# Powers of the whole rows ahead of the adding scatters, whole rows normed on two engines, the seventh expert's finished rows ahead of the eighth's preparation

**Trace summary.** How to read it: one execution, slowest core, us unless ns; L and a number is a source line. 1 busy time by engine, 2 the same in 40 slices (tenths; PEclk the granted TensorE clock), 3 DMA queues, 4 the chain that set the end, 5 groups by cost and what they waited for, 6 DMA issues and landing times. The chain is left out here.

```text
span 2678.6 us, 50407 instructions
## 1 busy us (share of the span) xinstructions
PE 2564.4 (96%) x16600; PEld 2364.2 (88%) x16600; DVE 2376.2 (89%) x3459; ACT 2207.0 (82%) x4934; POOL 2189.3 (82%) x2270
## 2 busy tenths in 40 slices
PE   7999999999999999999999999999999988899997
PEld 6899999999999999999999999999999987677775
DVE  6999999999999999999999999999999998412245
ACT  5999999999999999999999999999999994211122
POOL 4898888889888888989888888989888896654546
PEclk9999999999999999999999999999999999699999
DMA  3222222222222222222222222222222222443464
GB/s 98 63 75 80 78 82 76 80 76 80 75 80 79 77 80 79 77 80 75 79 79 81 77 78 77 75 80 78 80 76 83 70 78 58 136 100 69 109 209 145
DMA packets 147569, 228.26 MB, mean 85 GB/s; under 512 B 39660, under 2 KB 85612, under 8 KB 146156
## 3 DMA queue, kind: packets, MB, share of 16 engines
q1 hardware_dynamic: 124228, 189.22, 24.2%
q0 software_dynamic: 11040, 15.15, 3.0%
q10 hardware_dynamic: 12040, 20.67, 2.3%
HBM read 190.85 MB, written 34.10 MB: 84 GB/s over the span
## 5 line engine op out<-in xcount | busy, mean ns | idle before, releaser
L1065 POOL TENSOR_TENSOR H<-H,CB 128x640 f32<-128x640 f32 (+1 forms) x824 | 1206.0, 1478 | 122.8 <-DVE H L808 120.9
L808 DVE TENSOR_TENSOR_SCAN H<-DA,PM 128x704 f32<-128x704 f32 (+1 forms) x824 | 1297.4, 1595 | 0.0
L521 ACT ACTIVATE DA<-DT,SM 128x160 f32<-128x160 f32 (+1 forms) x3200 | 1068.9, 422 | 1.5 <-POOL DT L956 0.3
L1101 PE MATMUL YB<-H,ID 128*128 128x160 f32 (+1 forms) x6592 | 1032.5, 308 | 0.2 <-POOL H L1065 0.2
L1101 PEld LDWEIGHTS YB<-H,ID 128*128 128x128 f32 x6592 | 971.2, 190 | 16.4 <-issue 11.2
L776 DVE TENSOR_TENSOR PM<-PM,BB 128x640 f32<-128x640 f32 (+1 forms) x824 | 667.4, 810 | 0.2
L530 ACT ACTIVATE DA<-DA 128x2560 f32<-128x2560 f32 x204 | 473.1, 2320 | 1.7
L973 POOL TENSOR_TENSOR FC<-SN,HALF 128x4 f32<-128x4 f32 x206 | 232.4, 1128 | 38.7 <-DVE SN L815 34.7
L1114 PE MATMUL PAZ<-XN,RB 128*128 128x160 f32 x1648 | 249.6, 305 | 7.8 <-POOL XN L940 4.4
L1124 PEld LDWEIGHTS PAZ<-XB,CD 128*128 128x128 f32 x1664 | 237.5, 188 | 16.8
L1124 PE MATMUL PAZ<-XB,CD 128*128 128x160 f32 x1664 | 243.1, 297 | 0.0
(11 more groups left out here) (205 smaller groups left out, 2968.0 us busy)
## 6 DMA issues: line engine op xcount, KB each, us to landing
BB<-Bd SPq DMA_DIRECT2D x208, 320.0 KB, 3.4
CB<-Cd SPq DMA_DIRECT2D x206, 320.0 KB, 3.4
W<-in_w ACTq DMA_DIRECT2D x16, 1024.0 KB, 8.1
XT<-in_xT SPq DMA_DIRECT2D x52, 160.0 KB, 2.2
XR<-in_xp SPq DMA_DIRECT2D x208, 40.0 KB
X2d<-VV SPq DMA_DIRECT2D x208, 40.0 KB
YA<-VV SPq DMA_DIRECT2D x208, 40.0 KB
XFB<-YA SPq DMA_DIRECT2D x6, 1024.0 KB, 11.9
```

The lines of the kernel that those rows point to most:

```text
L521: eng.activation(DA[:, c0:c0 + k1, :, a, m, 1:11].rearrange("p c b t -> p b c t"), DT[:, j % 2, a].rearrange("p b (c t) -> p b c t", c=2)[ ...
L808: eng.tensor_tensor_scan(H[:, q % 3, u, 0:n], decays(c, g)[:, u], DBX(u)[:, 0:n], 0.0, ALU.mult, ALU.add).then_inc(s_scan, 1)
L1065: eng.tensor_tensor(h, h, cb, ALU.mult).then_inc(s_hc, 1)
L1101: mm = eng.matmul(yv, ID[:], hv[:, :, :, n, 0:w], start=False, stop=n == 15)
```

**Starting point.**

| what | before |
|---|---|
| time, median of three | 2680.76 us |
| time of the profiled execution | 2680.78 us |
| its span in the profile | 2678.6 us |
| busy over the span: PE, DVE, ACT, POOL | 96%, 89%, 82%, 82% |
| the eight blocks of YA loaded | issued from 2582.13, the last landed at 2607.79 us |
| the seventh expert's adding scatters (six, in pairs) | start at 2608.99, 2617.32, 2627.33 us |
| the eighth expert's rows gathered (`kept_rows(1)`) | 2638.64 to 2646.34 us |
| the last six results of TensorE | 2643.46 to 2664.42 us |
| last scatter of the output | starts at 2670.75 us |

**Reference program.**

```python
def _L0_ffn_ref(x, w_router, w1, b1, w2, b2):      # x: 8 x 1024 rows of 256, E = 8 experts, K = 2
    probs = jax.nn.softmax(xf @ w_router, axis=-1)
    gate, eidx = jax.lax.top_k(probs, K)
    ...
    expert_in = jnp.zeros((E, C, Ds)).at[e_flat, p_flat].add(contrib)        # C = 768 slots
    h = jax.nn.relu(jnp.einsum('ecd,edh->ech', expert_in, w1) + b1[:, None, :])
    expert_out = jnp.einsum('ech,eho->eco', h, w2) + b2[:, None, :]
    tok = expert_out[e_flat, p_flat].reshape(N, K, -1)
    y = jnp.sum(tok * gate[..., None], axis=1)
x = _layernorm(x + _L0_attn_ref(x, ...))      # a state-space layer: some 2260 us of the time
x = _layernorm(x + _L0_ffn_ref(x, ...))
```

**Modification.**

`shares` gives ScalarE 7 of each block's 8 rows and VectorE 1, GpSimd none (before: 6, 1 and 1 for the first five blocks, 5, 2 and 1 for the last three). GpSimd raises the first five blocks' variances ahead of the seventh expert's six scatters, and the last three one after each pair of scatters. VectorE norms the seventh expert's slots before it adds the eighth's bias term, where it did so after.

```diff
--- before.py
+++ after.py
@@ -1425,7 +1425,7 @@
             return bank(3 + 22 * (E - 1) + 16 + i)
 
         def shares(b):
-            return (6, 7) if b < 5 else (5, 7)
+            return (7, 7)
 
         def done(b, part):
             return sum((shares(n)[0], shares(n)[1] - shares(n)[0], 8 - shares(n)[1])[part] for n in range(b + 1))
@@ -1443,7 +1443,6 @@
                 ja, jp = shares(b)
                 eng.wait_ge(s_x3a, done(b, 0))
                 eng.dma_start(o[:, 0:ja], rows(b)[:, 0:ja]).then_inc(s_out, 16)
-                eng.wait_ge(s_x3p, done(b, 1))
                 eng.wait_ge(s_x3v, done(b, 2))
                 eng.dma_start(o[:, ja:8], rows(b)[:, ja:8]).then_inc(s_out, 16)
             eng.wait_ge(s_out, 32 * B)
@@ -1685,13 +1684,13 @@
                         for k in range(7 + 3 * c, min(10 + 3 * c, 14)):
                             part(k)
 
+            eng.wait_ge(s_vp, B + 1)
+            slot_normed(0, 6)
             eng.wait_ge(s_v[1], 96)
             eng.wait_ge(s_gg[(E - 1) % 3], 96 * ((E - 1) // 3 + 1))
             for i in range(6):
                 eng.scalar_tensor_tensor(V[:, 1, i], B2[:, E - 1], GG[:, 42 + i, E - 1:E], V[:, 1, i],
                                          ALU.mult, ALU.add).then_inc(s_vs, 1)
-            eng.wait_ge(s_vp, B + 1)
-            slot_normed(0, 6)
             for i in range(6):
                 eng.wait_ge(s_y, 3 * (E - 1) + i + 1)
                 eng.wait_ge(s_vs, 4 + i)
@@ -1753,13 +1752,6 @@
                 eng.wait_ge(s_va, b + 1)
                 eng.tensor_tensor(SD[:, b], SD[:, b], HALF[:], ALU.pow).then_inc(s_vp, 1)
 
-            def normed(b):
-                x = rows(b)
-                eng.wait_ge(s_nm, b + 1)
-                for j in range(*shares(b)):
-                    eng.tensor_scalar(x[:, j], x[:, j], SD[:, b, j:j + 1], NM[:, b, j:j + 1],
-                                      ALU.mult, ALU.add).then_inc(s_x3p, 1)
-
             def kept_rows(k):
                 for n in range(3):
                     eng.wait_ge(s_yo[n], 32 * (E - 2 + k))
@@ -1786,10 +1778,8 @@
                 gates(e + 2)
                 if e == E - 2:
                     kept_rows(0)
-                    row_scale(0)
-                    row_scale(1)
-                    normed(0)
-                    row_scale(2)
+                    for b in range(5):
+                        row_scale(b)
                     eng.wait_ge(s_v[0], 96)
                     for b in range(B):
                         eng.wait_ge(s_xf[b], 16)
@@ -1805,18 +1795,8 @@
                                 ap=IG[:, 1, 2 * i + h:2 * i + h + 1].bitcast(U32), axis=0),
                             in_=YS[:, i % 3, h], in_offset=None, bounds_check=B * LP - 1, oob_is_err=False,
                             compute_op=ALU.add).then_inc(s_yo[i % 3], 16)
-                    if e == E - 2 and c < 2:
-                        normed(c + 1)
-                        row_scale(c + 3)
-                    if e == E - 2 and c == 1:
-                        normed(3)
-                        row_scale(5)
-            normed(4)
-            row_scale(6)
-            normed(5)
-            row_scale(7)
-            normed(6)
-            normed(7)
+                    if e == E - 2:
+                        row_scale(5 + c)
             kept_rows(1)
             slot_scale(0, 6)
             eng.wait_ge(s_idx, 13)
```

**Estimate beforehand.** The prediction took TensorE's last expert and the slot work behind it to bound the end: 5.4 us from earlier results plus 2.6 us from the vanished backlog, 8.0 in all, gave 2672.8 us, 8 in 10 between 2670.0 and 2677.0.

**Effect.** New time over old: 0.9973, so close to no change.

The kernel after takes 2673.49 us (median of nine runs, 2671.88 to 2674.54) against 2680.76 us (nine runs, 2678.78 to 2681.76): a ratio of 0.9973, 95% interval 0.9963 to 0.9983, or 7.3 us. The profiled execution took 2674.54 us and its span is 2672.7 us.

What follows compares the result with a forecast made beforehand.

Steps and rivals of the forecast that it cites:

- TensorE was said to set the end: In the last 75 us, TensorE's last expert and the short slot work behind it set the end, not other engines' throughput.
- 5.4 us from TensorE's earlier results: Eighth expert's last results on TensorE start at about 2638.1 instead of 2643.46 us, 5.4 us sooner.
- TensorE's stops: TensorE's waits of 2.04 and 2.80 us, from VectorE's biases waiting for GpSimd's late powers, were to go.
- ScalarE's 19 us: ScalarE becomes the limit from about 2618.7: YS, blocks 4 to 7 at 7 rows, eight HT, in all 19 us.
- its 11 further rows: ScalarE's 11 more rows (5.6 us) were said to be already in its 19 us sum.
- The backlog's 2.6 us: Between TensorE's end and the last scatter's start, 6.3 us shrinks to about 3.7 without backlog, giving 2.6 us more.
- The 3.7 us: Time from TensorE's end to the last scatter's start once the backlog is gone, about 3.7 us.
- The gather 8 us earlier: GpSimd's gather of the eighth expert's rows comes about 8 us earlier, as GpSimd norms nothing and sends last scatters sooner.
- nobody waits for the first adding scatters: GpSimd's first scatters start some 3.5 us later, at no cost because nobody waits for them.
- The slower way: Last blocks' biases stay late and ScalarE's 11 more rows push the last HT out, ending near 2684 us; slower: chance 0.04.

Runs made afterwards that it cites:

- the gather sooner: The kernel after with block 6's power moved behind the last pair of adding scatters instead of ahead of it; 2671.72 us, ratio to before 0.9966.

**Why the prediction was right, and where it was wrong.**

**The main cause.** The kernel is 7.3 us faster because GpSimd's serial chain to the last scatter of the output starts sooner: the gather of the eighth expert's rows came 17.57 us behind TensorE's start on that expert instead of 23.80, 6.2 us sooner, and from gather to last scatter it took 31.22 instead of 32.11 us, 0.9 less. In that second part lies VectorE's new order: with the order alone put back, the last scatter came 1.2 us later. Together they are the 7.1 us by which the tail shrank. Of the 6.2 us, 3.9 come from the last pair of adding scatters, which starts 8.60 instead of 12.49 us behind TensorE's start, and 2.3 from the time between that pair and the gather, in which GpSimd no longer norms rows. With one power moved behind that pair in the changed kernel, the gather came a further 2.28 us sooner and the end 1.92, TensorE untouched; with half of TensorE's last work left out, its last result came 10.4 us sooner and the end did not move at all.

**The total held.** Forecast were 2672.8 us and a range of 2670.0 to 2677.0; measured 2673.49. In part that was luck, as the path was the wrong one.

**The failed step: TensorE was said to set the end.** The forecast counted 5.4 us from TensorE's earlier results. Leaving out half of that last work in the changed kernel left the last scatter at 48.80 us (48.79 with all of it). TensorE's gain was needed without being the cause: with the results held back 7 us in the changed kernel, to where they were before, it took 2677.42 us, 3.9 more. The sum came out near because both chains hung on the same late powers and moved by similar amounts, GpSimd's gather by 6.2 us and TensorE's last result by 6.6 us.

**TensorE's stops** of 2.04 and 2.80 us were said to go, and went, but they were undercounted: its last result came 6.6 us sooner (49.58 to 43.02), not 5.4. Behind the stops the clock was reduced, which had cost another 1.9 us: 12.28 us for 32 instructions that take 10.40 at full clock. The forecast had priced the stops alone. That page of the Trainium skill called "TensorE: Matmul & The Clock Gate" says, under "What's actually happening", that the clock has two levels, 1.2 and 2.4 GHz, set by how busy TensorE has been; the granted clock of 0.50 behind the stops and 1.00 without them agree.

**ScalarE's 19 us** of work between the seventh expert's last result and its own last piece of the hidden layer (HT) held: from 2619.61 to 2638.01 are 18.4 us, and the results waited 1.23 us for it. The forecast said that its 11 further rows are in that sum; only 7 of them are, as blocks 4 to 7 went from 21 rows to 28, and the other 4 were normed ahead of it. All this was off the path to the end.

**The backlog's 2.6 us**, said to vanish between TensorE's end and the last scatter, was mis-sized: it gave 0.6. The last scatter starts 5.77 us behind TensorE's end instead of 6.33. The 3.7 us said of a chain without backlog is nearly right as a bound: 3.85 and 3.86 us were measured in the two runs in which TensorE did set the end (one power moved behind the last adding scatters, and the results held back). In the changed kernel GpSimd is never that free.

**The gather 8 us earlier** was 6.2. Two things stand in its way that the forecast had not counted. It now waits for the last adding scatter to land, 6.17 us from that scatter's start. And the forecast said that nobody waits for the first adding scatters, which start 3.5 us later. They started 3.6 us later, and the others stood in line behind them: the last pair's rows were ready at 2620.52, and GpSimd, working without a break, began the pair at 2624.63.

**The parts do not add up singly.** The row shares alone took 2679.88 us against 2680.64 (no difference within the interval), the powers alone 2677.65 (an interval that just reaches no difference), both without VectorE's new order 2674.87, all three 2673.49. With the shares alone the late powers remain, ScalarE's added rows end at 2642.79 and the last gather's landing takes 6.26 us instead of 2.70, beside their transfer. With the powers alone GpSimd's rows delay the gather and the last bias, and a stop of 3.35 us ahead of the results brings half clock again. Each takes away what the other leaves standing.

**The slower way** that the forecast named (the last blocks' biases stay late, and ScalarE's further rows push the hidden layer out) did not occur, because the waits at the biases of 4.05 and 3.43 us went to none and only the last block's bias still waited, 1.09 us. The shares alone are near that case: the time did not rise, and the stretch to the last scatter was 0.7 us longer in its one trace.

**What to carry to other kernels.**

When a tail has two chains that feed the last instruction, write both down as sums and take the later one: a stop on the busiest engine is worth nothing at the end unless its chain is the later, yet it caps what the other can bring. Small work that another engine stands waiting for (a power of 128x8 at 1.6 us) belongs ahead of an engine's long serial issues, but no more of it than is waited for, as all that follows in that queue moves back. Bulk work is best kept off the engine that issues the last gathers. A gather that waits for a scatter's landing gains only as much as that scatter moves, so look at what stands just ahead of it: moving one 1.6 us power behind the last pair of scatters brought a further 1.9 us in the trace and 1.8 in the median.

**What the runs showed that was not expected.**

- In the kernel before, stops of 2.04 and 2.80 us, with 1.56 us of work between them, were followed by a granted clock of 0.50. With the row shares alone, stops of 0.99 and 3.29 us were too, and 32 instructions took 13.42 us instead of 10.40. With the powers alone, one stop of 3.35 us behind 20.80 us of unbroken work was followed by 0.50 and by 22.64 us for results that take 20.96 otherwise. A stop of 1.23 us in the kernel after was followed by 1.00.
- A VectorE instruction of 128x8 with two SBUF inputs took 1.57 us beside GpSimd's rows in one trace and 0.27 in another; without them mostly 0.16.
- The second scatter of the output took 2.33 us of GpSimd's time in all three traces in which the slots' rows and then the eighth expert's bias adds ran on VectorE in one piece (2643.04 to 2647.44 in the kernel after), and 0.99 with the order put back. Adds beside a scatter are not enough for it: with the gather sooner, the adds began 1.16 us behind the rows, at 2642.03, and the scatter at 2643.09 took 1.08 us. What it is stays open.
- The last of the six adding scatters took 5.6 to 7.4 us from its start to its landing over the eight traces, the five ahead of it 3.7 to 5.0 us in the kernel after. The 1.54 us of GpSimd's time is the smaller part of what the next reader waits for. The last gather landed in 2.7 to 6.3 us, the later the closer it stood behind the last transfer of block rows.
